# A four-part GNN forward pass: the node rows' message product moved into the sixth edge phase, and the message sum formed in PSUM

### What does this kernel compute?

```python
h = jnp.maximum(_layernorm(x, axis=-1), 0.0)
node_feat = _mlp(h, W_node, b_node, g_node, beta_node)
edge_feat = _mlp(edge_attr, W_edge, b_edge, g_edge, beta_edge)
row, col = src, dst
message = jnp.concatenate([h[row], h[col], edge_feat], axis=1)     # 25000 x 288
message = _mlp(message, W_msg, b_msg, g_msg, beta_msg)             # relu(message @ W_msg + b), then batch norm
agg = jax.ops.segment_sum(message, col, num_segments=50000)
x = x + agg + node_feat
```

### What was edited?

In `sixth_e`, PE now also multiplies the turned rows with the second third of `W_msg` into a new PSUM bank `pV` that holds half a step; ACT copies it out, and the product is stored in `e_h3` in place of the normalized rows. In `edges5` the spread rows are thus products already. The turns, their copies and the products of the message phase are gone. PE adds the spread rows and the gathered rows into the PSUM bank by two matmuls of 384 columns with the identity for each half step, and the edge term as before; the DVE addition is gone, and ACT rectifies from PSUM into `msg`. The bank `pM` is double-buffered.

```diff
-            h_out = {"first": 0, "gat": 0, "last": 3 if edge else None}.get(kind)
+            h_out = {"first": 0, "gat": 0}.get(kind)
...
+            if to_message is not None:
+                own_w = sb("own_w", [D, D])
+                pV = ctx.enter_context(nc.psum_tensor(f"{name}_pV", [P, HALF, D], F32))
...
-                def store_h(t):
-                    if kind == "last" and edge:
-                        sp.wait_ge(s_h.sem, s_h.at(t.s + 1))
-                        sp.nop(nofuse=True)
-                        in_two(sp, rows_of(stores[3][0], t.s), buf_h(t), s_out[3][t.c % R_h])
-
                 def store_back(t):
                     sp.wait_ge(s_ev.sem, s_ev.at(per * (t.s + 1)))
                     sp.nop(nofuse=True)
                     if kind in ("join", "last"):
                         sp.wait_ge(s_ev2.sem, s_ev2.at(per * (t.s + 1)))
                         sp.nop(nofuse=True)
-                    for j in range(fronts, min(3, len(stores))):
+                    for j in range(fronts, len(stores)):
...
                 def back(t):
                     stored(act, t, 1)
                     if kind == "last":
+                        if to_message is not None:
+                            stored(act, t, 3)
                         for a in range(2):
+                            if to_message is not None:
+                                act.wait_ge(s_mm.sem, s_mm.at(2 * t.s + a + 1))
+                                nc.scalar.copy(buf_out(3, t)[:, a * HALF:(a + 1) * HALF, :], pV[:, :, :])\
+                                    .then_inc(s_own.sem, 1)
                             act.wait_ge(s_ev.sem, s_ev.at(2 * t.s + a + 1))
                             nc.scalar.copy(buf_out(1, t)[:, a * HALF:(a + 1) * HALF, :], pO[:, a, :, D:2 * D])\
                                 .then_inc(s_ev2.sem, 1)
...
                             for k in range(HALF):
                                 last = pe.matmul(pO[:, a, k, 0:width], hT[:, t.c % R_hT, a, k * P:(k + 1) * P],
                                                  wide[:, :], start=True, stop=True)
+                            if to_message is not None:
+                                if t.after(1) or a:
+                                    pe.wait_ge(s_own.sem, s_own.at(2 * t.s + a))
+                                for k in range(HALF):
+                                    last = pe.matmul(pV[:, k, :], hT[0:D, t.c % R_hT, a, k * P:(k + 1) * P],
+                                                     own_w[:, :], start=True, stop=True)
                             last.then_inc(s_mm.sem, 1)
                         return
...
-            w = sb("w", [D, D])
             x, f = sb("x", [P, R, K, D]), sb("f", [AGG, 4, K * P])
-            xT = sb("xT", [D, 2, 2, HALF * P])
             msg = sb("msg", [P, 2, K, AGG])
...
-            pX = banks.enter_context(nc.psum_tensor(f"{name}_pX", [D, 2, 2, 512], F32))
-            pM = banks.enter_context(nc.psum_tensor(f"{name}_pM", [P, 2, 512], F32))
+            pM = banks.enter_context(nc.psum_tensor(f"{name}_pM", [P, 2, 2, 512], F32))
             pN = banks.enter_context(nc.psum_tensor(f"{name}_pN", [P, D], F32))
...
-                    sp.dma_start(w[:, :], A["L3_gnn_W_msg"][D:2 * D, :]).then_inc(s_w.sem, 16)
...
-                            pool.wait_ge(s_pre.sem, s_pre.at(t.s - R + 1))
+                            pool.wait_ge(s_mm.sem, s_mm.at(t.s - R + 1))
...
-                    def sum_up(t):
-                        dve.wait_ge(s_mm.sem, s_mm.at(t.s + 1))
-                        dve.wait_ge(s_g[t.s % R].sem, s_g[t.s % R].at(16 * K * (t.s // R + 1)))
-                        if t.after(2):
-                            dve.wait_ge(s_st.sem, s_st.at(t.s - 1))
-                        dve.tensor_tensor(msg[:, t.b, :, 0:D].rearrange("p (a k) c -> p a k c", a=2),
-                                          pM[:, :, 0:HALF * D].rearrange("p a (k c) -> p a k c", k=HALF),
-                                          x[:, t.s % R].rearrange("p (a k) c -> p a k c", a=2), ALU.add)\
-                            .then_inc(s_pre.sem, 1)
-
...
-                    written_out(ESTEP, [(0, sum_up), (1, run),
-                                        (0, lambda t: base(t.s))])
+                    written_out(ESTEP, [(0, run), (0, lambda t: base(t.s))])
 
                 @block.scalar
                 def _(act):
                     act.wait_ge(s_set.sem, s_set.at(1))
 
-                    def rows_back(t):
-                        act.wait_ge(s_tx.sem, s_tx.at(t.s + 1))
+                    def relu(t):
+                        act.wait_ge(s_mm.sem, s_mm.at(t.s + 1))
                         if t.after(2):
-                            act.wait_ge(s_mm.sem, s_mm.at(t.s - 1))
-                        nc.scalar.copy(xT[:, t.b], pX[:, t.b, :, 0:HALF * P]).then_inc(s_xT.sem, 1)
-
-                    def relu(t):
-                        act.wait_ge(s_pre.sem, s_pre.at(t.s + 1))
-                        nc.scalar.activation(msg[:, t.b, :, 0:D], msg[:, t.b, :, 0:D], ACT.Relu).then_inc(s_relu.sem, 1)
-
-                    written_out(ESTEP, [(0, rows_back), (1, relu)])
+                            act.wait_ge(s_st.sem, s_st.at(t.s - 1))
+                            act.wait_ge(s_run.sem, s_run.at(links * (t.s - 1)))
+                        nc.scalar.activation(msg[:, t.b, :, 0:D].rearrange("p (a k) c -> p a k c", a=2),
+                                             pM[:, t.b, :, 0:HALF * D].rearrange("p a (k c) -> p a k c", k=HALF),
+                                             ACT.Relu).then_inc(s_relu.sem, 1)
+
+                    written_out(ESTEP, [(0, relu)])
 
                 @block.tensor
                 def _(pe):
@@ -2335,34 +2329,34 @@
                     gram_edge(pe, gram, zeros, True)
                     pe.wait_ge(s_first.sem, s_first.at(32))
                     pe.matmul(pN[:, :], pick[:, :], first[:, :], start=True, stop=True).then_inc(s_next.sem, 1)
-                    pe.wait_ge(s_w.sem, s_w.at(16))
                     pe.wait_ge(s_spread.sem, s_spread.at(1))
 
-                    def turn(t):
+                    def terms(t):
+
+
+                        pe.wait_ge(s_g[t.s % R].sem, s_g[t.s % R].at(16 * K * (t.s // R + 1)))
+                        pe.wait_ge(s_q[t.c % 4].sem, s_q[t.c % 4].at(16 * (t.turn(4) + 1)))
                         if t.after(2):
-                            pe.wait_ge(s_xT.sem, s_xT.at(t.s - 1))
-                        for k in range(K):
-                            last = pe.transpose(pX[:, t.b, k // HALF, (k % HALF) * P:(k % HALF + 1) * P],
-                                                rows_[:, t.s * K + k, :], ident[0:P, 0:P])
-                        last.then_inc(s_tx.sem, 1)
-
-                    def product(t):
-                        pe.wait_ge(s_xT.sem, s_xT.at(t.s + 1))
-                        if t.after(1):
-                            pe.wait_ge(s_pre.sem, s_pre.at(t.s))
-                        pe.wait_ge(s_q[t.c % 4].sem, s_q[t.c % 4].at(16 * (t.turn(4) + 1)))
-                        for k in range(K):
-                            a, at = k // HALF, slice((k % HALF) * P, (k % HALF + 1) * P)
-                            here = pM[:, a, (k % HALF) * D:(k % HALF + 1) * D]
-                            pe.matmul(here, xT[:, t.b, a, at], w[:, :], start=True, stop=False)
-                            last = pe.matmul(here, f[:, t.c % 4, k * P:(k + 1) * P], wmsg[:, :], start=False, stop=True)
+                            pe.wait_ge(s_relu.sem, s_relu.at(t.s - 1))
+                        for a in range(2):
+                            here = pM[:, t.b, a, 0:HALF * D]
+                            at = slice(t.s * K + a * HALF, t.s * K + (a + 1) * HALF)
+                            pe.matmul(here, ident[0:P, 0:P], rows_[:, at, :].rearrange("p k c -> p (k c)"),
+                                      start=True, stop=False)
+                            pe.matmul(here, ident[0:P, 0:P],
+                                      x[:, t.s % R, a * HALF:(a + 1) * HALF, :].rearrange("p k c -> p (k c)"),
+                                      start=False, stop=False)
+                            for k in range(HALF):
+                                last = pe.matmul(pM[:, t.b, a, k * D:(k + 1) * D],
+                                                 f[:, t.c % 4, (a * HALF + k) * P:(a * HALF + k + 1) * P], wmsg[:, :],
+                                                 start=False, stop=k == HALF - 1)
                         last.then_inc(s_mm.sem, 1)
 
                     def total(t):
                         pe.wait_ge(s_relu.sem, s_relu.at(t.s + 1))
                         gram_step(pe, gram, msg[:, t.b]).then_inc(s_st.sem, 1)
 
-                    written_out(ESTEP, [(0, turn), (1, product), (2, total)])
+                    written_out(ESTEP, [(0, terms), (1, total)])
...
```

(26 more changed lines are left out.)

### Where does the old version spend its time?

The page is one execution under the profiler, slowest core; times in us unless marked ns, Lnnn a source line. Parts: engine busy times, 40 slices in busy tenths (PEclk is TensorE's granted clock), DMA queues, the critical chain, the costliest instruction groups (busy, mean ns, idle before and its releaser), DMA issues. The chain is left out here.

```text
span 6217.9 us, 73021 instructions
## 1 busy us (share of the span) xinstructions
PE 3177.3 (51%) x15968; PEld 2734.6 (44%) x15968; DVE 3756.1 (60%) x10478; ACT 2035.2 (33%) x4702; POOL 3806.8 (61%) x2829
## 2 busy tenths in 40 slices
PE   4765464677654643661344502656656657166400
PEld 4744332576442333661233402556556657156300
DVE  5523575176337722994666689855568767566744
ACT  5745211211111122662455604722235546011000
POOL 5767377586773776604888425478468414786187
PEclk8656586866566776555555555555667778566555
DMA  6844342999553366997999705555468759677532
GB/s 175 245 108 118 97 97 68 170 262 255 157 160 91 97 98 105 254 249 178 221 243 246 194 1 111 143 129 136 119 169 240 218 178 285 143 174 181 136 80 66
DMA packets 950678, 994.82 MB, mean 160 GB/s; under 512 B 653973, under 2 KB 741998, under 8 KB 949819
## 3 DMA queue, kind: packets, MB, share of 16 engines
q1 hardware_dynamic: 762460, 825.05, 51.0%
q0 software_dynamic: 187984, 167.32, 12.5%
HBM read 529.61 MB, written 462.40 MB: 160 GB/s over the span
## 5 line engine op out<-in xcount | busy, mean ns | idle before, releaser
L1246 POOL DMA_INDIRECT d_y<-edges_full,out_idx x400 | 480.2, 1201 | 291.8 <-DVE edges_full L1683 170.5
L1851 POOL DMA_INDIRECT totals<-t_c,now_idx x400 | 520.0, 1300 | 190.7 <-issue 144.2
L1771 PE MATMUL edges_pY<-edges_w,edges_zc 96*125 96x384 f32 x800 | 391.4, 658 | 211.5 <-DVE edges_msg L1698 173.2
L1891 POOL DMA_INDIRECT own_xs<-t_g,src_idx x200 | 258.4, 1292 | 295.9 <-POOLq L724 235.2
L2434 POOL DMA_INDIRECT out_dram<-out_x,fin_idx x201 | 271.1, 1349 | 213.4 <-issue 213.1
L1771 PEld LDWEIGHTS edges_pY<-edges_w,edges_zc 96*125 96x125 f32 x800 | 197.6, 255 | 403.2 <-DVE edges_msg L1698 209.8
L2256 POOL DMA_INDIRECT edges_x<-t_v,now_idx x200 | 332.2, 1661 | 67.5 <-issue 60.1
L418 POOL DMA_INDIRECT place<-t_pos,src_idx x200 | 264.9, 1324 | 100.9 <-issue 78.2
L1040 PE MATMUL fourth_pT<-ident,fourth_h 125*96 125x125 f32 x400 | 94.3, 416 | 454.1 <-ACT fourth_h L978 454.1
L1239 POOL DMA_INDIRECT edges_xs<-t_x,src_idx x200 | 264.6, 1323 | 100.1 <-issue 54.9
L1501 DVE TENSOR_TENSOR edges_zk<-edges_pT,edges_hdT 96x1000 f32<-96x1000 f32 x50 | 59.8, 1196 | 412.5 <-PE edges_pT L1554 412.5
(11 more groups left out here) (531 smaller groups left out, 10856.8 us busy)
## 6 DMA issues: line engine op xcount, KB each, us to landing
t_g<-third_out SPq DMA_DIRECT2D x50, 700.0 KB
agg_c<-d_y SPq DMA_DIRECT2D x100, 339.5 KB
fourth_in<-t_g SPq DMA_DIRECT2D x100, 336.0 KB
z_t<-edges_zk SPq DMA_DIRECT2D x50, 375.0 KB
edges_zc<-z_t SPq DMA_DIRECT2D x50, 375.0 KB
t_h<-first_h SPq DMA_DIRECT2D x50, 364.0 KB
t_x<-second_h SPq DMA_DIRECT2D x50, 364.0 KB
e_rx<-own_xd SPq DMA_DIRECT2D x26, 672.0 KB
```

Of the source, the lines that this page charges most:

```text
L1246: pool.indirect_dma_start(out=table, out_offset=GATHER(ap=out_idx[:, s * K + k:s * K + k + 1], axis=0), in_=sums[:, k, :], in_offset=None) ...
L1771: last = pe.matmul(pY[:, k, 0:H * D], zc[:, t.c % 4, k * P:(k + 1) * P], w[:, :], start=True, stop=True)
L1851: pool.indirect_dma_start(out=rows_[:, t, :], out_offset=None, in_=table, in_offset=GATHER(ap=now_idx[:, t:t + 1], axis=0)).then_inc(s_g[r ...
L1891: pool.indirect_dma_start(out=ring[:, b, k, :], out_offset=None, in_=t_g, in_offset=GATHER(ap=idx[:, s * K + k:s * K + k + 1], axis=0))\
```

### How fast was the old version?

| what | value |
|---|---|
| time of 3 runs: median (lowest to highest) | 6197.57 us (6178.66 to 6207.02) |
| the profiled execution: its time, its span | 6219.9 us, 6217.9 us |
| PE busy, granted clock over the span | 51%, 0.629 |
| DVE busy, ACT busy, POOL busy | 60%, 33%, 61% |
| DMA moved over the span | 994.82 MB, 160 GB/s |

### What was expected?

The prediction took the message steps to be bound by a ring over two steps, not a busy engine. Its terms, 20 - 3 + 10 = 27 us slower, gave 6225 us, range 6185 to 6265.

### Did it help?

Slower: a run takes 0.57% more time than it did.

The kernel takes 6235.74 us after the change (median of 5 runs, 6229.97 to 6244.56), against 6200.5 us before (5 runs, the three of the table ahead of the change among them). The ratio is 1.0057, with a 95% interval of 1.0032 to 1.0082: slower by about 35 us. The two profiles show where. The table gives the length of three stretches of each profiled execution; `sixth_e` runs from its first load to the memset of `msg` with which the message phase begins, the message phase from there to the first load of the last phase, and the last phase to the end of the span.

The account below looks back on a forecast made before the run.

Parts of the forecast that it names:

- less 3 at their start: Message phase: the shorter way into the first step gives back 3 us.
- The message steps are bound by a ring over two steps: Message steps: store, loads, features, PE, sums and next store set the pace, not a busy engine; 34.5 us for two steps.
- PE's part becomes about 8.8 us, 1.7 more: Message steps: eight products, 3.5 us, plus four identity matmuls, 5.3 us; about 20 us over 12 turns.
- The price of 1.32 us for a 384-column matmul: Message steps: each identity matmul taken as two records of 658 ns, so four take 5.3 us.
- The case named as the strongest one for a faster kernel, a rising clock: Message steps: wide matmuls halve, PE's part below 5 us, about 6175 us in all; faster by over 0.5% given 0.15.
- the two message terms: Message phase: about 20 us more for PE's part over 12 turns, less 3 for the shorter way into the first step.
- I estimate 0.4 us a step, about 10 us over 26 steps: Sixth edge phase: more copies, matmuls and a half-step bank lengthen the loop between PE and ACT, about 10 us.
- Bytes stay the same: Sixth edge phase: bytes moved unchanged, with DMA 0.91 busy at 289 GB/s mid-phase.

### Why the total was forecast rightly and its parts wrongly

The forecast was +27 us, from 20 for a longer PE part in the message steps, less 3 at their start, and 10 in the sixth edge phase. Measured are +35 us by the ratio of 1.0057. The total is near, and the parts are not: by the two profiles the message phase lost 1.0 us and the sixth edge phase 30.7. That the total came near is luck: 17 us too much in one part stand against 21 us too little in the other.

**The main cause of the measured loss** is the sixth edge phase, 238.6 us before and 269.3 after. There PE now makes a second product of each half step, the nodes' own one, into a single bank, and raises one signal behind both products. DVE's evictions of the first product wait for that signal, so they also wait for the own product; and the own product of a second half waits for ACT's copy of the first half, which stands in ACT's queue behind the root of a newer step. DVE's wait for PE at its evictions rose from 10.1 to 52.6 us. It takes both, the late signal and the wait for the copy. With the signal for DVE raised ahead of the own product, and all work unchanged, the phase took 253.6 us, against 269.3 and 273.1 in two profiles of the changed form. With the signal left behind the own product, but without ACT's copies and PE's wait for them, it took 248.2 us. Without the own product it had taken 238.6 and 234.7. By the means of the two profiles of each form, 236.7 and 271.2 us, the loss is 34.5 us, of which the place of the signal has 17.6.

Some 10 us of the loss lie at the end of the phase, where the last steps drain: from the first DVE operation of the last step on it took 31.5 us before, 41.9 after, and still 40.7 with the signal moved. There the work itself counts: with PE's eight more matmuls a step, but no copy of them, the end took 37.7 us, and with ACT's two more copies a step and the later store of the fourth table, but without those matmuls, 34.1.

DVE's own operations also took longer in the phase, 181.5 us for 511 instructions, against 170.6 before and 170.7 with the signal moved. Seven small operations a step, most of them on the statistics, have most of it: 61.8 us, against 53.5 and 51.7. Each of them that took over 0.5 us ended together with a POOL operation on 125 x 768 elements. Whether this slowed the steps, or came of their slower rhythm, is not shown.

**"The message steps are bound by a ring over two steps": right.** The ring goes from the store of the output rows over the next loads, the edge features, PE, the sums and the output rows back to that buffer's store. It took 34.5 us in a turn before and 33.5 in one after. With PE's wait for the features moved behind the matmuls that don't need them, PE's part on the ring fell from 7.0 to 3.7 us and the message phase from 546.9 to 514.4 us. That is most of what PE's part lost: 3.3 us in each of 12 turns would be 39 us. The transposes, the copies to SBUF and DVE's spare time were not on it, and taking them away gained nothing, as forecast: ACT was freed of 24 us and DVE of 21 in these steps, and they did not get shorter.

**"PE's part becomes about 8.8 us, 1.7 more": the step that was mis-sized.** It measured 6.98 us in a step after and 7.05 in one before (medians of 25 steps: 6.7 and 7.0). The four identity matmuls took 4.3 us of the 6.98, where the forecast had 5.3, and the eight edge products 2.7, where it had 3.5. The price of 1.32 us for a 384-column matmul was read wrongly: it is twice the mean duration of a record of an earlier phase, 658 ns, but those records overlap, and 800 of them took 391.4 us, 0.98 us for two, at a granted clock of 0.74 and 0.77 in the phase's two stretches. By that price PE's part would have grown by 0.4 us and not by 1.7. It is luck that 1.32 us fits the lower clock of the message steps: in the first half of a step, at a granted clock of 0.50, two identity matmuls took 2.69 us. In the second half, most of it at 1.00, they took 1.62, and its eight edge records 1.01 us, where the first half's took 1.83. The granted clock over the steps rose from 0.61 to 0.70. The case named as the strongest one for a faster kernel, a rising clock, thus happened, but for half of a step: it took back the 1.7 us and no more. The new message phase put on the old sixth edge phase has a ratio of 0.9995 to the kernel before (0.9973 to 1.0017); the 17 us that the forecast had for the two message terms together would be 1.0027.

Of TensorE's clock the Trainium skill says, on its page "TensorE: Matmul & The Clock Gate" (section "What's actually happening"), that the lower level is the default and that activity releases it. This case agrees in that from the fifth on each message step of the kernel after begins at the slow rate, after 5 to 12 us in which PE stood idle, and ends at the fast one.

**"I estimate 0.4 us a step, about 10 us over 26 steps" in the sixth edge phase: the second mis-sized term.** It measured 30.7 us: 20.3 ahead of the last step's first DVE operation, 0.8 a step, and 10.4 behind it, where the forecast had nothing. The forecast named the half-step bank and the loop between PE and ACT, and priced only the slack of ACT and of the transfers. It did not follow who else waits for the signal that PE now raises later. DVE's queue makes the statistics of the newest step, then evicts an older one, then goes on; with the wait it stands in the loop itself. In the trace DVE's second eviction began at 5215.42 us, 1.91 us after the engine had come free, for the own product that ACT's copy had let start at 5213.83 us.

**"Bytes stay the same", with the phase near the transfers' limit: right, and no protection.** The bytes moved are the same, 994.8 MB; the share of the DMA engines in the phase fell from 0.81 to 0.73, since the loop on the engines became the longer one.

What stays open: a bank of its own for each half of the own product, or ACT's copy ahead of the root in its queue, was not tried. By the Trainium skill's page "PSUM — Partial Sum Buffer" (section "Specifications (TRN2)") there are eight banks, each of 512 float32 values in a partition; by that size the products take four in this phase, the turned rows two, the Gram matrix one and the own product one, so that none is left. No run here shows the number. The 5 us by which the 25 message steps are longer after (431.8 against 426.7 us), and the 4 us by which the part ahead of them is shorter, are near the differences between profiles of the same code (545.8 to 548.9 us for the whole phase in the runs that keep its code), and their cause is open.

### What carries over to other kernels?

When work is added behind an existing product, ask who waits for that product's signal, and raise the signal ahead of the new work: here the place of one semaphore increment was worth 17.6 us of a 34.5 us loss, by the profiles. A single PSUM buffer ties PE to the place of the copy in the copying engine's queue, and through PE's signals every engine that waits for PE. What it costs shows in the steps and once more where the last steps drain. In a loop bound by a ring of transfers, put ahead of the wait all that doesn't need what is waited for: four matmuls of each step moved ahead of it were worth 32.5 us, while the work taken off ACT and DVE beside the ring was worth nothing.

### What did the runs show of the hardware?

The clock of TensorE differed between the message steps of the two kernels, and why is open. Before, the step that began at 5657.66 us was 11 us of 96-column and 97-column matmuls and turns behind 6.8 us of idling, at a granted clock of 0.53, close to the lower of its two levels. After, the step that began at 5663.53 us with identity matmuls of 384 columns, behind 12.2 us of idling, stood at 0.50 for its first 4 us and at 1.00 in its last 2 us. The form of the matmuls doesn't settle it: the first two message steps of before, of the same 96 and 97 columns, ran at 1.00 from 5443.4 to 5452.0 us. What the levels cost: a 384-column record with the identity took 844 ns at the lower and 486 ns at the higher, and the median of the records with 96 columns was 415 ns before and 273 ns after. PE's busy time of the 25 steps fell from 256.1 us for 1392 records to 200.0 us for 1006.

A small DVE operation can take ten times as long beside POOL. L528, the last of the statistics of a step in the sixth edge phase, on 125 x 8 elements, has a median of 167 ns and a maximum of 1815 ns after the change; in the step that began at 5207.24 us it took 1.75 us and ended within 0.03 us of POOL's addition of 125 x 768 elements, which had begun 0.07 us ahead of it. That delay stands on the path of the phase's loop, as the root on ACT waits for L528. The Trainium skill's page "SBUF — State Buffer" (section "SBUF: two separate sides") describes an exclusive lock on a port pair that DVE and GpSimd (POOL) share, held for a whole instruction, which a DVE operation with two SBUF inputs meets beside a GpSimd operation that reads SBUF; this trace agrees, as L528 has two such inputs and POOL's addition reads SBUF.
